# A graph layer with indirect gathers: an explicit upper bound for the indices

### Which function is being tuned?

```python
h = jnp.maximum(_layernorm(x, axis=-1), 0.0)
node_t = h @ W_node + b_node
edge_t = edge_attr_128 @ W_edge + b_edge
messages = node_t[src] * edge_t
aggregated = jax.ops.segment_sum(messages, dst, num_segments=6250)
out = x + aggregated @ W_out + b_out
```

### What was edited?

The 50 early gathers from `x` (L316) and the 1562 gathers from `node_table` (L329) get `bounds_check=NT * P - 1`, which is 6271, the last row of both. No index of the data is above it. `oob_is_err` stays at its default, True. A third gather, in a branch that the data does not enter, is left as it is.

```diff
                 pool.indirect_dma_start(out=raw[:, r, :], out_offset=None, in_=x,
-                                        in_offset=bass.IndirectOffsetOnAxis(ap=src_early[:, r:r + 1], axis=0)
+                                        in_offset=bass.IndirectOffsetOnAxis(ap=src_early[:, r:r + 1], axis=0),
+                                        bounds_check=NT * P - 1
                                         ).then_inc(raw_landed, 16)
...
                     pool.indirect_dma_start(out=gathered[:, s, j, :], out_offset=None, in_=node_table,
                                             in_offset=bass.IndirectOffsetOnAxis(ap=src_stage[:, c, 8 * s + j:8 * s + j + 1],
-                                                                                axis=0)
+                                                                                axis=0),
+                                            bounds_check=NT * P - 1
                                             ).then_inc(rows_landed[s][j // 4], 16)
```

### What did one profiled run look like?

How to read it: one execution, slowest core, us unless ns; L and a number is a source line. 1 busy time by engine, 2 the same in 40 slices (tenths; PEclk the granted TensorE clock), 3 DMA queues, 4 the chain that set the end, 5 groups by cost and what they waited for, 6 DMA issues and landing times.

```text
span 2051.4 us, 35845 instructions
## 1 busy us (share of the span) xinstructions
PE 1734.8 (85%) x10471; PEld 1535.5 (75%) x10471; DVE 948.1 (46%) x2107; ACT 583.5 (28%) x1027; POOL 1535.4 (75%) x1622
## 2 busy tenths in 40 slices
PE   8879889888898887898888898798788898788887
PEld 6668778777787777787777787787677787677776
DVE  6455444444444444444444444444444454444443
ACT  6522222222222222222222222232222222222221
POOL 7677777777777777777777777777777777777774
PEclk9989999999999899999999999999999999999998
DMA  8745555555555555545555555555555555545553
GB/s 299 254 141 168 170 157 167 167 166 167 166 164 169 167 159 174 165 157 177 156 167 175 160 166 167 165 167 167 165 166 167 167 163 171 166 156 177 163 160 114
DMA packets 127777, 347.53 MB, mean 169 GB/s; under 512 B 30770, under 2 KB 45340, under 8 KB 127644
## 3 DMA queue, kind: packets, MB, share of 16 engines
q0 software_dynamic: 77376, 211.39, 35.0%
q1 hardware_dynamic: 44012, 128.92, 18.1%
q10 hardware_dynamic: 6256, 6.03, 0.9%
HBM read 333.39 MB, written 12.82 MB: 169 GB/s over the span
## 4 chain that ended last, share of the span: by engine, by line
POOL 25%; issue 23%; DMA 20%; PE 19%; DVE 9%; DVEq 5%; POOLq 0%; ACT 0%; SPq 0%; ACTq 0%
POOL gathered L329 25%; DMA gathered<-node_table,src_stage 19%; PE ps_A L830 10%; PE ps_E L816 7%; DVE msg L608 6%; DVEq L612 3%; DMA x_ring<-in_x 1%; PE ps_E L790 1%; DVE aggT L617 1%; DVEq L617 0%; DVEq L607 0%; DVE stat L488 0%; PE ps_E L780 0%; PE ps_B L857 0%; PE ps_B L839 0%
## 5 line engine op out<-in xcount | busy, mean ns | idle before, releaser
L329 POOL DMA_INDIRECT gathered<-node_table,src_stage x1562 | 1484.5, 950 | 481.5 <-issue 416.1
L830 PEld LDWEIGHTS ps_A<-sel,msg 128*128 128x128 f32 x6448 | 877.0, 202 | 422.4 <-issue 246.9
L830 PE MATMUL ps_A<-sel,msg 128*128 128x80 f32 x6448 | 886.6, 283 | 299.3 <-DVE msg L608 298.4
L816 PE MATMUL ps_E<-we_sb,e_sb 128*128 128x256 f32 x3224 | 899.8, 404 | 0.0
L401 ACT COPY ps_E<-bias 128x512 f32<-128x512 f32 x802 | 472.9, 590 | 1417.3 <-DVE msg L608 1414.8
L608 DVE TENSOR_TENSOR msg<-ps_E,gathered 128x512 f32<-128x512 f32 x781 | 536.2, 687 | 622.1 <-DMA gathered<-node_table,src_stage 579.8
L816 PEld LDWEIGHTS ps_E<-we_sb,e_sb 128*128 128x128 f32 x3224 | 582.3, 200 | 51.4 <-issue 0.5
L585 DVE TENSOR_TENSOR sel<-ps_I,rel 128x320 f32<-128x320 f32 x403 | 194.3, 482 | 132.5 <-issue 128.9
L617 DVE TENSOR_TENSOR aggT<-aggT,ps_A 128x160 f32 x403 | 129.7, 322 | 271.0 <-PE ps_A L830 193.7
L857 PE MATMUL ps_B<-wn_sb,hT_sb 128*128 128x256 f32 x200 | 63.6, 475 | 0.0
L316 POOL DMA_INDIRECT raw<-in_x,src_early x50 | 47.4, 948 | 15.1 <-issue 15.1
(11 more groups left out here) (67 smaller groups left out, 248.5 us busy)
## 6 DMA issues: line engine op xcount, KB each, us to landing
e_sb<-in_edge SPq DMA_DIRECT2D x202, 512.0 KB, 3.9
gathered<-node_table,src_stage POOLq DMA_INDIRECT x1562
x_ring<-in_x SPq DMA_DIRECT2D x12, 512.0 KB, 6.3
node_table<-msg SPq DMA_DIRECT2D x24, 256.0 KB, 4.9
x_ring<-in_x SPq DMA_DIRECT2D x23, 256.0 KB, 5.5
out<-out_sb ACTq DMA_DIRECT2D x23, 256.0 KB, 4.6
raw<-in_x,src_early POOLq DMA_INDIRECT x50
src_all<-in_src SPq DMA_DIRECT2D x1, 704.0 KB, 6.2
```

Source lines behind the costliest of these rows:

```text
L329: pool.indirect_dma_start(out=gathered[:, s, j, :], out_offset=None, in_=node_table, in_offset=bass.IndirectOffsetOnAxis(ap=src_stage[:, c ...
L816: last = nc.tensor.matmul(ps_E[j % 4][0:TE, t, :], e_sb[:, (j // 4) % 2, c * TE:(c + 1) * TE], we_sb[:], start=False, stop=True, skip_grou ...
L830: last = nc.tensor.matmul(ps_A[u % 2][:, h, 0:WIN], msg[0:TE, j % 4, t, h * P:(h + 1) * P], sel[0:TE, u % 2, 2 * r + t, :], start=(r == 0 ...
```

### How long did it take before?

| | before |
|---|---|
| median of 3 runs | 2053.44 us (2052.55 to 2056.73) |
| profiled execution, own time | 2053.22 us |
| its span | 2051.4 us |
| PE busy | 1734.8 us (85%) |
| POOL busy | 1535.4 us (75%) |
| DVE busy | 948.1 us (46%) |
| mean DMA rate | 169 GB/s |
| chain that ended last | POOL 25%; issue 23%; DMA 20%; PE 19%; DVE 9% |

### What did the forecast say?

The prediction took GpSimd's gathers, issued one at a time, to bound the kernel. Zero for the queue plus 1612 x 9.5 ns = 15 us for the check gave 2053.4 + 15 = 2069 us, range 2045 to 2180.

### Did it help?

Change in run time: +5.0%.

| | before | after |
|---|---|---|
| median | 2053.74 us (2052.55 to 2056.73, 4 runs) | 2158.23 us (2155.91 to 2159.6, 4 runs) |
| profiled span | 2051.4 us | 2154.1 us |
| instructions | 35845 | 37457 |
| granted TensorE clock, mean | 0.939 | 0.908 |

The ratio is 1.0499, with a 95% interval of 1.0485 to 1.0513; the quotient of the two medians, 1.0509, lies inside it. By the medians the kernel is slower by 104.5 us. The 1612 further instructions are one register write for each of the 1562 + 50 gathers.

The account below looks back on a forecast made before the run.

Parts of the forecast that it names:

- What bounds the kernel: GpSimd's 1562 table gathers, one every 1.25 us: their own pace bounds the kernel, 1562 x 1.254 is 1959 us.
- The queue: GpSimd's instruction queue: a register write ahead of each gather hides behind the 0.94 us of the gather before, counted zero.
- the term for the check inside the gather: In each of 1612 gathers, comparing indices with the bound adds 1% of 946 ns, 9.5 ns: 15 us in all.
- the price of an index: Inside the gather: 946 ns for 128 indices are 7.4 ns an index, to which comparing every index can only add.
- 95 ns, a tenth of those 7.4 ns: Inside the gather: if the comparison costs a tenth of an index's time, 95 ns a gather, 153 us in all.
- The early gathers: The 50 gathers at the start: each nanosecond more costs 0.05 us, and nothing hides it.
- The strongest rival: GpSimd's descriptor work takes a shorter path with a bound, say 5%, 47 ns: 1978 us; faster had chance 0.14.
- The likelier one, no change: The gather takes 946 ns as before, the kernel 2053 us; within 0.2% had chance 0.39.

### Why the direction was right and the size wrong

The main cause of the 5%: a gather with a bound keeps GpSimd busy 66 ns longer (mean 1016 ns instead of 950), GpSimd issues 1562 of them one behind the other with 0.30 us between, and nothing hides the growth. 1562 x 0.066 = 103.1 us, and the stretch from the first gather to the last grew by 103.1 us of a span that grew by 102.7 us.

- **What bounds the kernel.** The prediction said that the gathers' own pace does, and that every nanosecond more in a gather costs 1.562 us. That held. With the bound on every second gather of the table alone, GpSimd's gathers were busy 60.7 us longer and the kernel took 61.9 us longer (2113.81 us against 2051.92).
- **The queue.** The prediction counted zero for a register write ahead of each gather, since a wait and a semaphore increment already hid there. That held, and more firmly than it was argued: after the change there are 1562 writes of 29 ns each and the gap is still 0.30 us; with the bound written once into one register and no writes between the gathers, the kernel took 2154.46 us, 1.0498 of before, so the writes carry none of the 5%.
- **The step that failed** is the term for the check inside the gather, which takes 946 ns without a bound: "As an estimate I take 1% of the 946 ns, 9.5 ns". It measured 66 ns, seven times as much, and so 15 us became 104.5 us and 2069 us became 2158 us. The 1% stood on no row.
- **The reasoning under it failed too.** The prediction spread the 946 ns over 128 indices, 7.4 ns an index, and looked for the check in the price of an index. Gathers of 32, 64 and 128 indices without the bound take 864, 899 and 946 ns: an index, with its row, costs (946 - 864) / 96 = 0.85 ns, and some 837 ns, an extrapolation from the same two numbers, are there before the first index. The bound adds 53, 53 and 63 ns at those sizes: mostly a fixed cost of each gather. The prediction also named 95 ns, a tenth of those 7.4 ns for each of 128 indices. That figure lay nearer, but it would have been near for a wrong reason.
- **What the fixed cost consists of** is partly shown: with the error report off (`oob_is_err=False`) the median gather takes 998 ns instead of 1012 and the kernel 2131.67 us, so 14 ns belong to the option that makes an excess an error and 52 to the bound as such. What GpSimd does in those 52 ns no run shows.
- **The early gathers.** The prediction let the 50 gathers at the start cost 0.05 us for each nanosecond, with nothing to hide them. That failed too, with little weight: behind them GpSimd waits for the table, and that wait took up most of what they lost. The last of them started 3.3 us later (69.2 us instead of 65.9), and GpSimd's wait for the table behind them shrank from 6.0 to 3.5 us. The first gather of the table started at 73.6 us instead of 72.9, and at 73.9 us in a kernel whose early gathers have no bound, so even those 0.7 us are not surely theirs.
- **The strongest rival**, a shorter path with a bound and 1978 us, did not come: the shortest bounded gather of 128 indices took 1007 ns, the median unbounded one 946. The likelier one, no change, needed less than 2.5 ns more a gather; it was 66.

TensorE's granted clock fell from 0.939 to 0.908 on the mean, and its matmuls were busy 1787.1 us instead of 1734.8. It is tempting to count that as a second cause. But the growth of the gathers accounts for the whole difference already, and at 1.32 us a tile TensorE had more room than before: ahead of its matmuls that sum the messages it waited 349.6 us in all for the multiplications by the gathered rows, 298.4 us before. The group before and after (busy us, mean ns of one, then the idle time before and its releaser):

```profile
L830 PE MATMUL ps_A<-sel,msg 128*128 128x80 f32 x6448 | 886.6, 283 | 299.3 <-DVE msg L608 298.4
L832 PE MATMUL ps_A<-sel,msg 128*128 128x80 f32 x6448 | 916.4, 290 | 350.2 <-DVE msg L610 349.6
```

How far the busy time of a gather reaches shows at the end of the changed kernel, in its timeline of all engines:

```profile
2135.71 1.01 POOL L330 DMA_INDIRECT gathered<-node_table,src_stage  x1 [0.31 <-issue]
...
2138.95 0.69 DVE L610 TENSOR_TENSOR msg<-ps_E,gathered 128x512 f32<-128x512 f32 x1 [3.50 <-DMA gathered<-node_table,src_stage]
```

The last gather is over for GpSimd at 2136.72 us, and the multiplication that waits for its rows starts 2.23 us later. So the busy time does not include the landing of the rows. The Trainium skill, Perfetto Trace Analysis, section "DMA Instruction — SWDGE (GPSIMD)", says what it is: the profiler's end is "when the last DSP finishes generating descriptors", and not when the data has moved. This trace agrees that the data lands later, with those 2.23 us.

### What carries over to other kernels?

Where GpSimd issues gathers back to back and their pace bounds the kernel, an option of the gather is a price for each instruction and shows undiminished in the time: here 66 ns for an index bound (52 without its error report), 5% of this kernel for a check that never caught an index. Before pricing such an option by the index, take the gather's time with and without it at two sizes. If the difference hardly changes, as here, the cost is fixed; fewer and bigger gathers, not cheaper indices, would then thin it out, which no run here tried. And look for the instruction that an experiment removes or adds in the trace itself: two of six kernels here did not contain what their source asked for (the writes that nothing reads were gone, and a bound taken from one register through `snap` was still written before each gather).

### What did the runs show of the hardware?

- Without a bound, a gather of 32 rows of 1 KB keeps GpSimd busy for 864 ns and one of 128 rows for 946 ns: four times the rows for 82 ns more.
- An index bound that no index exceeds adds 53 ns at 32 and 64 indices and 63 to 66 ns at 128. That it is not proportional, and has a small step between 64 and 128, I had not expected.
- Making an index over the bound an error (the default) costs 14 ns a gather on its own, without any excess.
- A bounded gather directly behind an unbounded one takes 1.03 us, behind another bounded one 1.01 us. In that alternation the unbounded one pays nothing (0.94 to 0.95 us). But where a group of unbounded gathers of 64 indices followed a group of bounded ones of 128, its first two took 0.92 and 0.93 us and the later ones 0.90. So it may be less the bound than any change from one kind of gather to another; the cause is open.
